# An attention and expert kernel: four banks in one ring, and two norms applied by ScalarE

## The chip, the cores and the metric

The kernel runs on one core of a Trainium2 chip. The metric is the device time of one execution in microseconds. A core has five engines that run their own instruction streams in order: TensorE (PE, matrix products), VectorE (DVE), ScalarE (ACT), GpSimd (POOL) and SyncE (SP, which issues most DMAs). They wait for one another by semaphores.

## The reference

The input x has 8 batches of 512 tokens with 128 channels. The block is causal attention with 16 heads of 8 channels, and then a mixture of 8 experts with the best two for each token; both have a layer norm ahead and a residual around them.

```python
n = layernorm(x)                                    # per token
q, k, v = split(n @ W_qkv.T + b_qkv)                # 16 heads of 8
p = softmax(causal(q @ k.T * 8 ** -0.5))
x = x + (p @ v) @ W_proj.T + b_proj
n = layernorm(x)
top, idx = top_k(n @ Wg, 2)
gate = softmax(top)
for e in range(8):                                  # only tokens that chose e count
    h = layernorm(n) * ln_w[e] + ln_b[e]
    y += (gelu(h @ fc1_w[e] + fc1_b[e]) @ fc2_w[e] + fc2_b[e]) * gate_e * alpha[e]
x = x + y
```

## The kernel before

A batch has four groups of four heads, 32 groups in all. A list `schedule`, written by tables of numbers, holds every stage of the program; each engine walks through it and issues its own part of each stage. The clock of the list is a tick: a group has 12 ticks, and one unit of its probabilities (the rows of one or two heads for 512, 384, 256 or 128 queries) belongs to each. Ticks are counted here from 0 to 11 within a group.

The stages of a group:

- `pass1` at even ticks: TensorE writes scores into one of two halves of `scores` (two banks each), VectorE takes the row maxima (L981). Pass1 m waits until the reduction m - 2 is done.
- `max_parts` and `maxT`: POOL splits the maxima, TensorE transposes them (tick 6), VectorE copies them, SP stores them into the stacked operand for the second pass.
- `pass2` at odd ticks, for two units at once: TensorE writes scores less their maximum into two banks of the ring (L706, L711), ScalarE takes the exponential of each (L854). The second pass runs 27 ticks behind the first, so tick 3 holds units 0 and 1, tick 7 units 4 and 5, and tick 1 units 10 and 11.
- `pv`: four rows of products of the probabilities with v (L725), summed in the bank `acc_bank`, at ticks 10, 2, 4 and 6. Row 0 has 512 queries and each later row 128 fewer.
- `pv_out`, `o_store`: at tick 7 ScalarE copies `acc_bank` to `oT` (L859), SP stores it. Row 0 of the next group waits for the copy.

A batch adds, once each: the norm of x (`ln_stats`, `ln_agg`, a power on POOL, `ln_apply` on VectorE at tick 6 of its group A), its transposes `xnT` at tick 8, the projections q, k and v with splits in three bf16 parts (`split`, ScalarE and POOL), the projection of the output (`proj`), the second norm z (`r_stats` to `r_z`, VectorE), `zT`, `gate`, the choice of experts (`r_top`, `r_comb`, `rank`) and the dispatch of rows by POOL.

The exponentials and all small products of TensorE share `banks`, a ring of three. It is dealt out in turn when the program is built, and the stage that used the bank last is the one that is waited for:

```python
    for i, s in enumerate(ring):
        bank_of[s] = i % RING if i <= last_pass2 else RING - 1
        used_before[s] = last_use.get(bank_of[s])
        last_use[bank_of[s]] = s
```

After attention the rows of each expert come in 39 tiles (`turn_z`, `fc1`, `fc2`, `turn_y`); there `fc2` uses `acc_bank`.

Of the kernel before, what the change touches and what calls it, by code (L numbers as in the profile page):

```python
# [9 lines left out]
ALU = mybir.AluOpType  # L10
# [26 lines left out]
PV_ORDER = tuple(sorted(range(len(ROW_END)), key=lambda row: ROW_END[row]))  # L37
PLACES = 11
LAG = 27
PV_LAG = 4  # L40
# [17 lines left out]
RING = 3  # L58
P_RING = 12
# [15 lines left out]
def build(nc, x, wqT, wkT, wvT, bq, bk, bv, wpT, bp, wg, alpha, wpack, out):  # L75
# [32 lines left out]
    for g in range(G):  # L108
# [3 lines left out]
        at(n + LAG + UNITS + PV_LAG, "pv_out", g)  # L112
        at(n + LAG + UNITS + PV_LAG, "o_store", g)
# [34 lines left out]
    schedule, unread = [], []  # L148
# [5 lines left out]
    def add(*stages):  # L154
        for s in stages:
            if s[0] in MISC:
                read_misc()
                unread.append(s)
            schedule.append(s)
# [9 lines left out]
    for n in range(END + PLACES - 3):  # L169
# [4 lines left out]
        if 0 <= n - LAG < G * UNITS and (n - LAG) % HALVES == 0:  # L174
            add(*(("pass2", n - LAG + t) for t in range(HALVES)))
# [3 lines left out]
        add(*extra.pop(n, []))  # L179
# [55 lines left out]
    with ExitStack() as ctx:  # L235
# [10 lines left out]
        acc_bank = ctx.enter_context(nc.psum_tensor("acc_bank", [P, 512], F32))  # L246
# [37 lines left out]
        ratio = sb("ratio", [P, NT])  # L284

# [91 lines left out]
        s_xn, s_z = sem("s_xn"), sem("s_z")  # L377
        s_fill = sem("s_fill")
# [71 lines left out]
        def probs_of(n):  # L450
            _, u, w, heads = unit_of(n)
            return probs[:, u, 0:len(heads) * w].rearrange("p (h w) -> p h w", w=w)
# [175 lines left out]
        def _(pe):  # L628
# [86 lines left out]
            def pv(g, row):  # L715
# [656 lines left out]
```

## Time and profile before

| | |
|---|---|
| median of 3 runs | 559.15 us (556.91 to 559.92) |
| the profiled execution | 559.13 us |
| its span, first to last instruction | 557.1 us |
| busy: PE, DVE, ACT, POOL | 456.9, 351.7, 319.0, 257.3 us |
| mean granted clock of TensorE | 0.973 |

The span is what the profile divides; some 2 us lie around it. Attention fills the first 385 us or so, and the experts the rest. Busy time alone does not name the bound: an engine that is busy for less than the whole can wait in turn for another, and the timelines show which wait ends last.

### The profile page before, as it was taken

The numbers are of one execution on the slowest core, as the hardware profiler recorded it, in microseconds if no ns is written. First come the engines' busy times: TensorE is split into PE (matmuls) and PEld (weight loads), VectorE is DVE, ScalarE is ACT, GpSimd is POOL, SyncE is SP. The second block draws the span as 40 slices with busy tenths as digits, with TensorE's granted clock in tenths as the row PEclk, the third lists the DMA queues.
The fourth block names the chain that finished last, engine by engine and source line by source line (L and its number), as shares of the span: only waits on it lengthen the run. The fifth ranks groups of instructions, "written<-read, shape, count | busy, mean of one in ns | idle before, by whom it ended". The sixth has DMA issues, their size and how long they took to land.

```text
span 557.1 us, 13806 instructions
## 1 busy us (share of the span) xinstructions
PE 456.9 (82%) x4736; PEld 285.1 (51%) x4736; DVE 351.7 (63%) x900; ACT 319.0 (57%) x693; POOL 257.3 (46%) x371
## 2 busy tenths in 40 slices
PE   3378889889888888888888888878899999999930
PEld 1234434445345444444444444334788888888920
DVE  3476856878978878877888877863254821222216
ACT  2125776666666667657657656665554555555610
POOL 5754132143544445455454352441766774454520
PEclk9998999999999999999999999997999999999975
DMA  2514024124225134234224220314895696766539
GB/s 67 129 40 111 28 82 130 63 68 133 67 70 149 63 91 139 68 92 121 85 71 113 82 88 22 95 49 145 262 313 160 196 321 215 215 187 196 159 132 328
DMA packets 54069, 71.69 MB, mean 129 GB/s; under 512 B 11889, under 2 KB 39704, under 8 KB 54000
## 3 DMA queue, kind: packets, MB, share of 16 engines
q1 hardware_dynamic: 48336, 59.48, 36.2%
q0 software_dynamic: 4512, 8.70, 4.7%
q10 hardware_dynamic: 1152, 2.62, 1.4%
q8 instruction: 39, 0.64, 0.5%
q14 instruction: 30, 0.25, 0.1%
HBM read 36.49 MB, written 20.94 MB: 103 GB/s over the span
## 4 chain that ended last, share of the span: by engine, by line
PE 61%; DVE 15%; ACT 9%; issue 6%; DMA 5%; POOL 2%; SPq 1%; ACTq 0%; POOLq 0%; DVEq 0%
PE acc_bank L725 12%; PE acc_bank L797 10%; PE scores L788 10%; PE banks L706 7%; ACT probs L854 7%; DVE row_max L981 6%; PE banks L711 5%; PE banks L651 3%; PE scores L682 3%; PE scores L687 3%; DMA y_in<-y_dram 2%; PE banks L638 2%; DVE xn L936 2%; PE banks L740 2%; PE banks L656 2%
## 5 line engine op out<-in xcount | busy, mean ns | idle before, releaser
L981 DVE TENSOR_REDUCE row_max<-scores 128x2 f32<-128x1024 f32 (+2 forms) x192 | 196.8, 1041 | 62.0 <-PE scores L687 59.7
L854 ACT ACTIVATE probs<-banks 128x512 f32<-128x512 f32 (+2 forms) x384 | 181.6, 529 | 89.2 <-PE banks L711 88.5
L725 PE MATMUL acc_bank<-probs,v 128*32 128x512 f32 (+3 forms) x1024 | 97.1, 453 | 1.5 <-issue 0.8
L884 ACT ACTIVATE hidden<-scores,w_in 128x256 f32<-128x256 f32 (+1 forms) x156 | 62.6, 456 | 62.2 <-PE scores L788 62.2
L706 PE MATMUL banks<-causal_back,select 64*128 64x128 bf16 (+1 forms) x768 | 62.2, 238 | 40.1 <-ACT probs L854 38.7
L1326 POOL DMA_INDIRECT y_dram<-y,z_in x71 | 70.0, 986 | 53.2 <-DVE y L1165 36.8
L1287 POOL DMA_INDIRECT z_dram<-z,pos x64 | 63.3, 989 | 46.9 <-DVE pos L1073 29.0
L706 PEld LDWEIGHTS banks<-causal_back,select 64*128 64x128 bf16 x768 | 24.9, 94 | 113.5 <-ACT probs L854 73.1
L682 PE MATMUL scores<-causal,select 64*128 64x128 bf16 (+1 forms) x768 | 62.7, 239 | 12.3 <-DMA stack_k<-parts 7.0
L788 PE MATMUL scores<-hdnT,w_in 128*128 128x256 f32 (+1 forms) x312 | 68.5, 362 | 1.4 <-ACT hdnT L877 0.7
L687 PE MATMUL scores<-stack_k,stack_q 64*128 64x256 bf16 (+3 forms) x512 | 69.4, 304 | 0.0
L797 PE MATMUL acc_bank<-hidden,w_in 128*128 128x256 f32 (+1 forms) x312 | 68.1, 361 | 0.0
L711 PE MATMUL banks<-stack_q,stack_k 64*128 64x256 bf16 (+3 forms) x512 | 67.9, 296 | 0.0
L788 PEld LDWEIGHTS scores<-hdnT,w_in 128*128 128x128 f32 x312 | 55.3, 190 | 8.9 <-issue 2.0
L797 PEld LDWEIGHTS acc_bank<-hidden,w_in 128*128 128x128 f32 x312 | 53.0, 190 | 5.0
L682 PEld LDWEIGHTS scores<-causal,select 64*128 64x128 bf16 x768 | 35.8, 95 | 30.3 <-DVE row_max L981 11.2
L1165 DVE TENSOR_TENSOR y<-banks,z_in 128x256 f32<-128x256 f32 (+1 forms) x39 | 15.6, 400 | 44.3 <-PE banks L805 44.2
L1159 DVE TENSOR_SCALAR yT<-acc_bank,w_in 128x256 f32<-128x256 f32 (+1 forms) x39 | 17.8, 457 | 37.2 <-PE acc_bank L797 37.1
L725 PEld LDWEIGHTS acc_bank<-probs,v 128*32 128x32 f32 x1024 | 21.3, 109 | 28.0 <-issue 24.4
L1308 POOL CAST max_parts<-row_max 128x16 bf16<-128x16 f32 x64 | 14.7, 230 | 39.4 <-DVE row_max L981 36.6
L1296 POOL TENSOR_TENSOR parts<-qk,parts 128x512 bf16<-128x512 f32 x14 | 16.2, 1156 | 26.9 <-ACT parts L837 26.9
L687 PEld LDWEIGHTS scores<-stack_k,stack_q 64*128 64x128 bf16 x512 | 27.4, 97 | 0.8
(172 smaller groups left out, 525.0 us busy)
## 6 DMA issues: line engine op xcount, KB each, us to landing
w_in<-in_wpack SPq DMA_DIRECT2D x39, 516.0 KB, 3.9
o_dram<-oT SPq DMA_DIRECT2D x32, 256.0 KB, 2.0
stack_k<-parts SPq DMA_DIRECT2D x47, 128.0 KB, 2.4
stack_q<-parts SPq DMA_DIRECT2D x45, 128.0 KB
z_in<-z_dram SPq DMA_DIRECT2D x32, 132.0 KB, 3.7
xt<-in_x SPq DMA_DIRECT2D x8, 256.0 KB, 3.9
onT<-o_dram SPq DMA_DIRECT2D x8, 256.0 KB, 3.4
o_inv<-inv_dram SPq DMA_DIRECT2D x8, 256.0 KB
```

Source lines behind the costliest of these rows:

```text
L682: pe.matmul(used[t][:, :, w - P:w], select[rows(t), step, :], causal[rows(t), step, 0:per_bank, :], start=step == 0, stop=False, skip_grou ...
L687: mm = pe.matmul(used[t][:, j, :], q[rows(t), at_head, blk * P:blk * P + P], k[rows(t), at_head, 0:w], start=False, stop=True, skip_group_ ...
L706: pe.matmul(cols[t][:, :, 0:P], select[rows(t), step, :], causal_back[rows(t), step, 0:len(heads[t]), :], start=step == 0, stop=False, ski ...
L711: mm = pe.matmul(cols[t][:, i, :], k[rows(t), at_head, blk * P:blk * P + P], q[rows(t), at_head, blk * P:T], start=False, stop=True, skip_ ...
L725: mm = pe.matmul(acc_bank[32 * h:32 * h + 32, row * P:T], v1[:, b % 2, row, HPG * hg + h, :], p, start=(row == 0), stop=(row == PV_ORDER[- ...
L788: pe.matmul(half(scores[:, k, :], i), weights(i)[:, k * P:k * P + P], hdnT[:, i % 2, 0:rows_of(i)], start=True, stop=True)\
L797: mm = pe.matmul(half(acc_bank[:, :], i), weights(i)[:, F + k * C:F + k * C + C], hidden[:, i % 2, k, 0:rows_of(i)], start=k == 0, stop=k ...
L854: act.activation(probs_of(n), columns(n), ACT.Exp, scale=SCALE).then_inc(s_exp, 1)
L884: act.activation(hidden[:, i % 2, k, 0:rows_of(i)], half(scores[:, k, :], i), ACT.Gelu_apprx_tanh, bias=aux(i, 2 + k))\
L981: dve.tensor_reduce(largest, used, AX.X, ALU.max).then_inc(s_max, 1)
L1287: pool.indirect_dma_start(out=z_dram[:, :], out_offset=bass.IndirectOffsetOnAxis(ap=pos[:, b % 2, i:i + 1], axis=0), in_=z[:, b % 2, j, n, ...
L1326: pool.indirect_dma_start(out=y_dram[:, :], out_offset=bass.IndirectOffsetOnAxis(ap=z_in[:, i % Z_RING, n, ID:ID + 1].bitcast(U32), axis=0 ...
```

## The change

It has two parts. The first: `acc_bank` is given up and the ring has four banks, of which PV of a group takes one for its sum. The four rows of PV come at four ticks in a row (2, 3, 4 and 5) and `pv_out` at tick 6. A bank is no longer dealt in turn, but by a table of how many ticks a use is held to last. The probabilities have 24 buffers in place of 12, since PV reads them later. `fc2` uses bank 2 of the ring, which is free by then.

The second: the two norms are applied by ScalarE, as an activation with a factor (the reciprocal deviation) and a shift (minus the mean times that factor) per token. VectorE only computes the shifts. Waits go with it, for buffers that are written by another engine now.

```diff
-PV_ORDER = tuple(sorted(range(len(ROW_END)), key=lambda row: ROW_END[row]))
-PV_LAG = 4
+PV_LAG = 11
+ROWS = len(ROW_END)
+HELD = {"pass2": 3, "pv": ROWS + 2}
+HELD_MISC = 2.5
...
-RING = 3
-P_RING = 12
+RING = 4
+P_RING = 2 * UNITS
...
-        at(n + LAG + UNITS + PV_LAG, "pv_out", g)
-        at(n + LAG + UNITS + PV_LAG, "o_store", g)
+        at(n + LAG + PV_LAG + ROWS, "pv_out", g)
+        at(n + LAG + PV_LAG + ROWS, "o_store", g)
...
-        pg, pu = divmod(n - LAG - PV_LAG, UNITS)
-        if 0 <= pg < G and pu in ROW_END:
-            add(("pv", pg, ROW_END.index(pu)))
+        pg, row = divmod(n - LAG - PV_LAG, UNITS)
+        if 0 <= pg < G and row < ROWS:
+            add(("pv", pg, row), tick=n)
...
-    ring = [s for s in schedule if s[0] == "pass2" or s[0] in MISC]
+    ring = [s for s in schedule if s[0] == "pass2" or s[0] == "pv" and s[2] == 0 or s[0] in MISC]
     last_pass2 = ring.index(("pass2", G * UNITS - 1))
+    free_from = [0] * RING
     for i, s in enumerate(ring):
-        bank_of[s] = i % RING if i <= last_pass2 else RING - 1
+        bank_of[s] = min(range(RING), key=lambda bank: free_from[bank]) if i <= last_pass2 else RING - 1
+        free_from[bank_of[s]] = tick_of[s] + HELD.get(s[0], HELD_MISC)
...
-        acc_bank = ctx.enter_context(nc.psum_tensor("acc_bank", [P, 512], F32))
...
+            elif before and before[0] == "pv":
+                wait(eng, s_pvout, before[1] + 1)
...
                 if row == 0:
-                    wait(pe, s_pvout, g)
+                    wait_bank(pe, ("pv", g, 0))
...
             def turn_z(i):
                 if i == 0:
                     wait(pe, s_exp, G * UNITS)
+                    wait(pe, s_pvout, G)
...
-                if g > 0:
-                    wait(act, s_pv, NT * (g - 1) + PV_ORDER.index(NT - w // P) + 1)
+                if g > 1:
+                    wait(act, s_pv, ROWS * (g - 2) + NT - w // P + 1)
...
+            def ln_apply(b, n):
+                if n == 0 and b > 0:
+                    wait_filled(act, ("xnT", b - 1))
+                wait(act, s_shift, b + 1)
+                ins = act.activation(xn[:, n, :], xt[:, NT * b + n, :], ACT.Identity, bias=shift[:, n:n + 1], scale=rstd[:, n:n + 1])
+                if n == NT - 1:
+                    ins.then_inc(s_xn, 1)
+
+            def make_z(b):
+                wait(act, s_shift_two, b + 1)
+                wait(act, s_disp[b % 2], 16 * 2 * NT * (b // 2))
+                for n in range(NT):
+                    last = act.activation(z[:, b % 2, 0, n, 0:C], xt[:, NT * b + n, :], ACT.Identity, bias=shift_two[:, n:n + 1],
+                                          scale=rstd_two[:, 0, n:n + 1])
+                last.then_inc(s_z, 1)
...
-            def normalise(dst, src, by, tiles=range(NT)):
-                for n in tiles:
-                    last = dve.tensor_scalar(dst[:, n, :], src[:, n, :], mean_var[:, n, 0:1], by[:, n:n + 1],
-                                             ALU.subtract, ALU.mult)
-                return last
+            def shift_of(dst, by):
+                return dve.scalar_tensor_tensor(dst[:, :], mean_var[:, :, 0], -1.0, by, ALU.mult, ALU.mult)
...
+                if n == 0:
+                    wait(dve, s_rstd, b + 1)
+                    wait(dve, s_xn, b)
+                    shift_of(shift, rstd[:, :]).then_inc(s_shift, 1)
...
-                normalise(z[:, b % 2, 0, :, 0:C], xt[:, NT * b:NT * b + NT, :], rstd_two[:, 0, :]).then_inc(s_z, 1)
+                wait(dve, s_z, b)
+                shift_of(shift_two, rstd_two[:, 0, :]).then_inc(s_shift_two, 1)
...
+                wait(pool, s_xn, variance_no[0] - 1)
...
+                wait(pool, s_z, b)
```

TensorE in group A, from maxT at tick 6 to the transposes of xn at tick 8, as it stood. The pair of the second pass at tick 7 is the first of the two blocks of `banks<-causal_back`.

```order
L732 MATMUL banks<-ident_b,max_parts 64x128 [waits s_mpart,s_exp,s_free]
L706 MATMUL banks<-causal_back,select 128x128 [waits s_exp]
L706 MATMUL banks<-causal_back,select 128x128 x3
L711 MATMUL banks<-stack_q,stack_k 128x384 x2
L682 MATMUL scores<-causal,select 128x2x128 [waits s_max]
L682 MATMUL scores<-causal,select 128x2x128 x3
L687 MATMUL scores<-stack_k,stack_q 128x256 x4
L638 MATMUL banks<-ident,xn 128x128 [waits s_xn,s_free]
```

The same place now. (L718 and L723 are L706 and L711 of before, L744 is L732, L650 is L638, L694 and L699 are L682 and L687.)

```order
L744 MATMUL banks<-ident_b,max_parts 64x128 [waits s_mpart,s_exp,s_free]
L718 MATMUL banks<-causal_back,select 128x128 [waits s_exp,s_pvout]
L718 MATMUL banks<-causal_back,select 128x128 x3
L723 MATMUL banks<-stack_q,stack_k 128x384 x2
L694 MATMUL scores<-causal,select 128x2x128 [waits s_max]
L694 MATMUL scores<-causal,select 128x2x128 x3
L699 MATMUL scores<-stack_k,stack_q 128x256 x4
L650 MATMUL banks<-ident,xn 128x128 [waits s_xn,s_exp,s_free]
```

The order is the same, and the pair at tick 7 has one more wait: for `s_pvout`, which the copy of `oT` raises.

ScalarE in group A, from the exponentials of ticks 1, 3 and 5 on, as it stood.

```order
L854 ACTIVATE probs<-banks 128x256 [waits s_pv,s_pass2] x2
L854 ACTIVATE probs<-banks 128x512 [waits s_pv,s_pass2] x4
L854 ACTIVATE probs<-banks 128x384 [waits s_pv,s_pass2] x2
L859 ACTIVATE oT<-acc_bank 128x512 [waits s_ostore1,s_pv]
L818 ACTIVATE xnT<-banks 128x512 [waits s_fill]
```

And now.

```order
L865 ACTIVATE probs<-banks 128x256 [waits s_pv,s_pass2] x2
L865 ACTIVATE probs<-banks 128x512 [waits s_pv,s_pass2] x4
L884 ACTIVATE xn<-xt,shift,rstd 128x128 [waits s_shift,s_fill]
L884 ACTIVATE xn<-xt,shift,rstd 128x128 [waits s_shift] x3
L870 ACTIVATE oT<-banks 128x512 [waits s_ostore1,s_pv]
L865 ACTIVATE probs<-banks 128x384 [waits s_pv,s_pass2] x2
L829 ACTIVATE xnT<-banks 128x512 [waits s_fill]
```

The copy of `oT` has moved ahead of the exponentials of tick 7 (128x384), and the four norms stand ahead of it.

ScalarE from group B into group C, from the exponentials of tick 5 to the copy of `zT`, as it stood.

```order
L837 ACTIVATE parts<-qk32 128x512 [waits s_split_q]
L837 ACTIVATE parts<-qk32 128x512 [waits s_split_k,s_free,s_stack_k2]
L854 ACTIVATE probs<-banks 128x384 [waits s_pv,s_pass2] x2
L859 ACTIVATE oT<-acc_bank 128x512 [waits s_ostore0,s_pv]
L854 ACTIVATE probs<-banks 128x384 [waits s_pv,s_pass2] x2
L854 ACTIVATE probs<-banks 128x512 [waits s_pv,s_pass2] x2
L854 ACTIVATE probs<-banks 128x256 [waits s_pv,s_pass2] x2
L818 ACTIVATE zT<-banks 128x512 [waits s_fill]
```

And now.

```order
L848 ACTIVATE parts<-qk32 128x512 [waits s_split_q]
L848 ACTIVATE parts<-qk32 128x512 [waits s_split_k,s_free,s_stack_k2]
L870 ACTIVATE oT<-banks 128x512 [waits s_ostore0,s_pv]
L865 ACTIVATE probs<-banks 128x384 [waits s_pv,s_pass2] x4
L892 ACTIVATE z<-xt,shift_two,rstd_two 128x128 [waits s_shift_two]
L892 ACTIVATE z<-xt,shift_two,rstd_two 128x128 x3
L865 ACTIVATE probs<-banks 128x512 [waits s_pv,s_pass2] x2
L865 ACTIVATE probs<-banks 128x256 [waits s_pv,s_pass2] x2
L829 ACTIVATE zT<-banks 128x512 [waits s_fill]
```

The copy of `oT` follows the two splits (L848) directly, and the four norms of z stand between the exponentials of tick 9 and those of tick 11 (128x512).

## Rows read from the trace of the kernel before

**Rows 1.** The page, its first part: busy time of each engine, share, instructions.

```profile
PE 456.9 (82%) x4736; PEld 285.1 (51%) x4736; DVE 351.7 (63%) x900; ACT 319.0 (57%) x693; POOL 257.3 (46%) x371
```

**Rows 2.** Busy time by stretch: PE, PEld, DVE, ACT, POOL, clock, DMA share, GB/s.

```profile
195.00:240.00 45.00, 38.33 (x506) 19.73 (x501) 37.11 (x95) 30.39 (x65) 22.11 (x33) 1.00 0.32 94
```

**Rows 3.** The waits, whole span: waiting line, releaser, total us, times, longest.

```profile
PE banks L706 <- ACT probs L854: 38.7, 86, 0.8
```

**Rows 4.** The chain that ended last, in order of time: start, us, what.

```profile
145.75 1.23 DVE row_max L981
...
277.34 1.23 DVE row_max L981
```

**Rows 5.** Timeline of PE, 189 to 234: start, us, line, instruction, [idle before <-releaser].

```profile
190.03 0.40 PE L706 MATMUL banks<-causal_back,select 64*128 64x256 bf16 x4 [0.46 <-ACT probs L854]
...
190.35 0.29 PE L682 MATMUL scores<-causal,select 64*128 64x128 bf16 x4
...
190.79 0.85 PE L725 MATMUL acc_bank<-probs,v 128*32 128x384 f32 x8
...
194.63 0.29 PE L706 MATMUL banks<-causal_back,select 64*128 64x128 bf16 x4 [0.45 <-ACT probs L854]
...
196.60 0.63 PE L638 MATMUL banks<-ident,xn 128*128 128x128 f32 x4 [1.08 <-DVE max_rows L987]
...
229.55 0.29 PE L706 MATMUL banks<-causal_back,select 64*128 64x128 bf16 x4 [0.46 <-ACT probs L854]
...
230.67 0.29 PE L706 MATMUL banks<-causal_back,select 64*128 64x128 bf16 x4 [0.23 <-ACT probs L854]
```

**Rows 6.** Timeline of ACT, 188 to 235.

```profile
207.97 1.16 ACT L837 ACTIVATE parts<-qk 128x512 bf16<-128x512 f32 x2
209.00 0.88 ACT L854 ACTIVATE probs<-banks 128x384 f32<-128x384 f32 x2
209.75 0.63 ACT L859 ACTIVATE oT<-acc_bank 128x512 f32<-128x512 f32 x1
210.22 0.91 ACT L854 ACTIVATE probs<-banks 128x384 f32<-128x384 f32 x2
...
228.32 1.09 ACT L854 ACTIVATE probs<-banks 128x512 f32<-128x512 f32 x2 [0.68 <-PE banks L711]
```

**Rows 7.** Timeline of DVE, 189 to 234.

```profile
195.27 1.11 DVE L936 TENSOR_SCALAR xn<-xt,mean_var,rstd 128x128 f32<-128x128 f32 x4
...
211.08 2.20 DVE L936 TENSOR_SCALAR z<-xt,mean_var,rstd_two 128x128 f32<-128x128 f32 x4
```

**Rows 8.** Groups by line and shape: count | busy us, mean ns of one | idle, releasers.

```profile
L854 ACT ACTIVATE probs<-banks 128x512 f32<-128x512 f32 x192 | 104.1, 595 | 66.0 <-PE banks L711 65.4
...
L981 DVE TENSOR_REDUCE row_max<-scores 128x4 f32<-128x512 f32 x32 | 22.0, 688 | 4.6 <-PE scores L687 3.6 <-issue 0.4
...
L877 ACT ACTIVATE hdnT<-banks,w_in 128x256 f32<-128x256 f32 x32 | 17.9, 559 | 1.9 <-PE banks L778 1.9
...
L884 ACT ACTIVATE hidden<-scores,w_in 128x128 f32<-128x128 f32 x28 | 8.0, 369 | 5.5 <-PE scores L788 5.5
...
L877 ACT ACTIVATE hdnT<-banks,w_in 128x128 f32<-128x128 f32 x7 | 3.3, 473 | 0.0
...
L1120 DVE SCALAR_TENSOR_TENSOR start_at<-ahead,region 128x8 f32<-128x8 f32 x3 | 0.5, 167 | 0.1
```

**Rows 9.** Two stretches as in rows 2, then timeline of PE, 340 to 400.

```profile
370.00:375.00 5.00, 3.58 (x52) 1.40 (x50) 4.52 (x20) 3.91 (x8) 2.03 (x2) 1.00 0.04 14
375.00:380.00 5.00, 3.95 (x28) 1.52 (x26) 0.39 (x3) 2.53 (x6) 0.00 (x0) 0.66 0.64 155
...
368.45 1.06 PE L725 MATMUL acc_bank<-probs,v 128*32 128x512 f32 x8 [0.38 <-issue]
...
376.58 1.94 PE L725 MATMUL acc_bank<-probs,v 128*32 128x512 f32 x8 [0.38 <-issue]
378.45 1.12 PE L638 MATMUL banks<-ident,z 128*128 128x128 f32 x4
```

More of the change, by code:

```diff
@@ L152, in read_misc, with add @@
             schedule.append(("read", unread.pop()))
-    def add(*stages):
+    def add(*stages, tick=0):
         for s in stages:
+            tick_of[s] = tick
             if s[0] in MISC:
@@ L174, in build @@
         if 0 <= n - LAG < G * UNITS and (n - LAG) % HALVES == 0:
-            add(*(("pass2", n - LAG + t) for t in range(HALVES)))
-        pg, pu = divmod(n - LAG - PV_LAG, UNITS)
-        if 0 <= pg < G and pu in ROW_END:
-            add(("pv", pg, ROW_END.index(pu)))
-        add(*extra.pop(n, []))
+            add(*(("pass2", n - LAG + t) for t in range(HALVES)), tick=n)
+        pg, row = divmod(n - LAG - PV_LAG, UNITS)
+        if 0 <= pg < G and row < ROWS:
+            add(("pv", pg, row), tick=n)
+        add(*extra.pop(n, []), tick=n)
     rest = sorted(extra.items())
@@ L284, in build @@
         ratio = sb("ratio", [P, NT])
+        shift = sb("shift", [P, NT])
+        shift_two = sb("shift_two", [P, NT])
         z = sb("z", [P, 2, 2, NT, ROW])
@@ L440, in over_heads, with acc @@
             return rows_of_all.rearrange("p (a t) -> p a t", a=1).broadcast_to([HALVES * MAX_ROWS, H // HALVES, T])
+        def acc(g):
+            return banks[:, bank_of[("pv", g, 0)], :]
         def misc(*stage):
@@ L451, in probs_of @@
             _, u, w, heads = unit_of(n)
-            return probs[:, u, 0:len(heads) * w].rearrange("p (h w) -> p h w", w=w)
+            return probs[:, n % P_RING, 0:len(heads) * w].rearrange("p (h w) -> p h w", w=w)
         def wait_bank(eng, stage):
@@ L724, in pv @@
                     p = probs_of(g * UNITS + u)[:, h - UNIT[u][1][0], :]
-                    mm = pe.matmul(acc_bank[32 * h:32 * h + 32, row * P:T], v1[:, b % 2, row, HPG * hg + h, :],
-                                   p, start=(row == 0), stop=(row == PV_ORDER[-1]), tile_position=(0, 32 * h))
+                    mm = pe.matmul(acc(g)[32 * h:32 * h + 32, row * P:T], v1[:, b % 2, row, HPG * hg + h, :],
+                                   p, start=(row == 0), stop=(row == ROWS - 1), tile_position=(0, 32 * h))
                 mm.then_inc(s_pv, 1)
@@ L796, in fc2 @@
                     wait(pe, s_gelu, NK * i + k + 1)
-                    mm = pe.matmul(half(acc_bank[:, :], i), weights(i)[:, F + k * C:F + k * C + C], hidden[:, i % 2, k, 0:rows_of(i)],
+                    mm = pe.matmul(half(banks[:, 2, :], i), weights(i)[:, F + k * C:F + k * C + C], hidden[:, i % 2, k, 0:rows_of(i)],
                                    start=k == 0, stop=k == NK - 1)
@@ L858, in pv_out @@
                 wait(act, s_ostore[g % 2], 16 * (g // 2))
-                act.activation(oT[:, g % 2, :], acc_bank[:, :], ACT.Copy).then_inc(s_pvout, 1)
+                act.activation(oT[:, g % 2, :], acc(g), ACT.Copy).then_inc(s_pvout, 1)
             def put_v(b):
@@ L947, in ln_apply @@
             def ln_apply(b, n):
-                if n == 0 and b > 0:
-                    wait_filled(dve, ("xnT", b - 1))
-                wait(dve, s_rstd, variance_no[0])
-                ins = normalise(xn, xt[:, NT * b:NT * b + NT, :], rstd, (n,))
-                if n == NT - 1:
-                    ins.then_inc(s_xn, 1)
+                if n == 0:
+                    wait(dve, s_rstd, b + 1)
+                    wait(dve, s_xn, b)
+                    shift_of(shift, rstd[:, :]).then_inc(s_shift, 1)
             def split(b, i, step):
@@ L1012, in make_z @@
                 wait(dve, s_rtwo, b + 1)
-                wait(dve, s_disp[b % 2], 16 * 2 * NT * (b // 2))
-                normalise(z[:, b % 2, 0, :, 0:C], xt[:, NT * b:NT * b + NT, :], rstd_two[:, 0, :]).then_inc(s_z, 1)
+                wait(dve, s_z, b)
+                shift_of(shift_two, rstd_two[:, 0, :]).then_inc(s_shift_two, 1)
                 dve.tensor_tensor(ratio[:, :], var_two[:, 0, :], rstd_two[:, 0, :], ALU.mult).then_inc(s_ratio, 1)
@@ L1057, in combine @@
                 link(dve.tensor_reduce(alpha_of[:, :, :].rearrange("p j n -> p (j n)"), by_alpha[:, :, :], AX.X, ALU.add))
+                wait(dve, s_disp[b % 2], 16 * 2 * NT * (b // 2))
                 dve.tensor_copy(z[:, b % 2, :, :, ID].bitcast(I32), token_ids[:, :, NT * b:NT * b + NT])
@@ L1158, in fc2 @@
                 wait(dve, s_ty, i - 1)
-                dve.tensor_scalar(yT[:, i % 2, 0:rows_of(i)], half(acc_bank[:, :], i), aux(i, 6), None, ALU.add).then_inc(s_yT, 1)
+                dve.tensor_scalar(yT[:, i % 2, 0:rows_of(i)], half(banks[:, 2, :], i), aux(i, 6), None, ALU.add).then_inc(s_yT, 1)
             def turn_y(i):
```

7 lines of the change are left out of this document (3 added, 4 removed).

## The prediction

> **What bounds the kernel now.** I read the page's first lines, then the waits, the busy time by stage, the chain, and last the timelines of one batch. TensorE is busy 82% of the span [rows 1], and over a stretch of 45 us in the middle of attention 38.3 us, more than any other engine [rows 2]. The wait that stands out on it is that of the second pass (L706) for exponentials (L854), which free a bank of the ring of three: 38.7 us in 86 waits [rows 3]. Attention repeats itself: the same reduction of VectorE stands in the chain at 145.75 and three batches later at 277.34, so one batch takes 131.59 / 3 = 43.86 us [rows 4].
>
> I name the four groups of such a batch A, B, C and D, and a pair of the second pass after its tick, P1, P3 to P11. The batch read here begins with pass1 of group A at 189.08 and ends at 232.94. In it TensorE waits at three kinds of places [rows 5]: before P1 of each group (four waits of 0.46 to 0.49, 190.03 is one), before P9 of B, C and D (0.53, 0.23 and 0.23; 230.67 is one), and before P7 of each group (0.45 to 0.61; 194.63 and 229.55 are two). Besides, the transposes of xn wait 1.08 at 196.60 for VectorE. The sum is near 6 us of 43.86. VectorE and ScalarE are never late by themselves in steady state; they wait for TensorE.
>
> **The ring.** The fourth bank is no bank more: PV gives up its own and takes one of the ring from tick 2 until its copy. The banks are fixed when the program is built, and the order shows which wait each use has. P1 and P9 no longer need the exponentials of the pair just ahead. I count these waits as gone: 4 x 0.47 + 0.53 + 2 x 0.23 = 1.9 + 1.0 us a batch.
>
> P7 however gets the bank that PV has just used, so it now waits for the copy of oT as well. The copy itself comes behind the two exponentials of P5, because ScalarE runs in order. In D the exponentials of P5 end at 228.32 + 1.09 = 229.41 and P7 starts 0.14 later, at 229.55 [rows 5, 6]. The copy takes 210.22 - 209.75 = 0.47 in a row of activations [rows 6], so P7 comes 0.47 later. TensorE has nothing to do in that time: pass1 of tick 6, PV's last row and maxT lie ahead of P7 in both kernels, and behind it wait pass1 of tick 8, P9 and all that VectorE and ScalarE take from them. Four groups: **+1.9**.
>
> **Group A, the norm of xn.** Its four activations stand between the exponentials of P5 and that copy, and they wait for VectorE's shift, which stands where xn stood. VectorE came to xn at 195.27, behind its reductions [rows 7]. From there: shift 0.17 (the 128x8 operation of the same kind took 0.167), 0.1 to hand over, four norms, copy 0.47, 0.14 to TensorE. For a norm the nearest row is the activation with scale and bias from memory on 128 columns, 0.473 [rows 8]; two activations in a row overlap by 0.10 (2 x 0.595 against 1.09), so four take 0.47 + 3 x 0.37 = 1.58. P7 then starts at 195.27 + 0.17 + 0.1 + 1.58 + 0.47 + 0.14 = 197.73 in place of 194.63 [rows 5]: 3.10, of which 0.47 is counted already, so **+2.6**. The wait of 1.08 at the transposes of xn goes, as they come after P7. I bound a norm by 0.369 below (one operand from memory) and 0.559 above (256 columns) [rows 8]: four take 1.2 or 1.9. The Trainium skill (ScalarE: Activation LUTs, Rules for kernel authors) puts additions and multiplications on VectorE rather than ScalarE; the trace agrees, with four tiles of xn in 1.11 there. From the figures of the same page for an activation with two pointer operands I estimate four in a row at 1.64, by which the sum would be 0.1 a batch higher.
>
> **Group B, two splits.** ScalarE's two splits (L837) also lie between the exponentials of P5 and the copy. They take 209.00 - 207.97 = 1.03 [rows 6], and P7 of B waits them out: **+1.0**.
>
> **Group C, the norm of z.** The four norms of z now stand on ScalarE ahead of the exponentials of P11, and they wait for a shift that VectorE makes behind the reduction of tick 10. PV's row 0 of C takes the bank that the first of these exponentials frees. Counted from the end of the reduction of tick 8, for which pass1 of tick 0 waits: TensorE has pass1, P1 and pass1 to do, 0.14 + 0.44 + 0.32 + 0.44 = 1.34 by the starts at 190.03, 190.35 and 190.79 [rows 5], until it stands at PV. The other way is the reduction 0.6 (its row has 0.688 with its start), shift and hand-over 0.27, norms 1.58, exponential 0.6 [rows 8], 0.14 = 3.2. I take **+1.7**.
>
> **New small waits.** Without the old waits TensorE reaches pass1 of tick 0 sooner than VectorE has reduced tick 8 (0.4 in B and D); the ring's choice puts P11 of C behind the copy of v (0.5), and PV or q behind a single exponential or copy (0.2 each). No row shows them. Nothing if the other engines catch up, 2.3 if all occur; I take **+1.6**.
>
> **What costs nothing.** VectorE loses 1.11 + 2.20 us a batch [rows 7], but TensorE did not wait for it save at xn. The 24 buffers of probs, the moved wait on the dispatch, two waits on POOL and fc2's other bank are all met long before. SP now stores oT ahead of the row maxima; P3, which needs these, comes some 8 us behind P7.
>
> **The sum.** A batch: 1.9 + 2.6 + 1.0 + 1.7 + 1.6 - 1.9 - 1.0 - 1.1 = +4.8. Six batches have A, B and C beside PV: +28.8. Outside them: seven more groups like D at +0.4, the norm of batch 0 at the start +0.7, the norms of z of the last two batches +1.5, and in the last two groups, which have no pass1, -2.4 as their waits at P1 and P9 go: +2.6. That is +31.4.
>
> **The clock.** Near the end of attention the granted clock fell: TensorE was busy 3.58 of 5 us from 370 to 375, and 0.66 was granted from 375 to 380; PV's row 0 took 1.94 in place of 1.06 and four transposes 1.12 in place of 0.63 [rows 5, 9]. With what follows I take 1.5 for a fall to the lower level (1.2 of 2.4 GHz). Before P7 of A TensorE will now wait about 3.5 us at a time, longer than any of its waits ahead of that fall. I count three falls in six batches, +4.5; the bounds are none and two a batch (A and B), 18. The Trainium skill (TensorE: Matmul & The Clock Gate, HAM oscillation) warns that a wait that returns in each round of a loop can drop the clock in each round. No stretch of this trace has such a round.
>
> The profiled execution took 559.13 (span 557.1), and the median of the runs shown is 559.15. 559.13 + 31.4 + 4.5 = **595**. With norms at 0.369, no small waits and no fall a batch costs +2.4, and the time is 576; with norms at 0.559, all small waits and twelve falls 617. That is the forecast's own range.
>
> **Rivals.**
> - Clock in every batch: it falls in A and B of all six, 559.13 + 31.4 + 18 = 609. For it: the long waits. Against it: [rows 2] grant full clock through 45 us with a busy share of 85%, though TensorE waits in every group there. 0.15.
> - Faster: the ring's waits go, and the copy is no wait. Then a batch gives back 4.0, pays 0.8 in small waits, and the time is 559 - 6.5 x 3.2 = 538. It decides at P7 of C and D: ScalarE would have to finish the copy 0.95 us sooner, when TensorE has done maxT. Against it: the exponentials of P5 start right behind P5's matmuls [rows 5, 6], and nothing makes those earlier. 0.14.
> - No change (within 0.5%, 2.8 us, about what a measurement of this kernel can tell): the idle time at P7 is given back at P9 to P3, as ScalarE and VectorE catch up meanwhile. 559. 0.06.
> - A smaller loss, 562 to 576: part of it is given back so. 0.08. Above 617: 0.05.
>
> The forecast itself, 576 to 603, has 0.52. Slower is then 0.80, same 0.06, faster 0.14. The range 558 to 617 leaves out faster (0.14), a little of no change, and the top.
>
> **What would show it.** In the profile after: P7 released by the copy of oT, with idle time of about 0.95 in C and D, 2 in B and 3.5 in A; PV's row 0 of C waiting for an exponential about 1.7; no waits at P1 and P9; a period near 48.7; the granted clock below 1 in some batches. If P7 is released by an exponential with 0.5, if ScalarE's norms take under 0.3 each, or if the period falls below 43.86, the prediction is wrong.

## The result: 9% slower, and the profile after

| | before | after |
|---|---|---|
| median of 10 runs | 559.05 us (555.59 to 561.74) | 611.35 us (609.36 to 614.33) |
| ratio, 95% interval | | 1.0933 [1.0903, 1.0964] |
| the profiled execution, its span | 559.13, 557.1 us | 610.46, 608.6 us |
| mean granted clock of TensorE | 0.973 | 0.928 |

The forecast was 595 with a range of 558 to 617. The direction came as forecast, and so did the waits; the loss by TensorE's clock was put far too low, and 16 us are missing from the sum.

The page's first part, which answers to [rows 1]:

```profile
PE 480.7 (79%) x4736; PEld 291.5 (48%) x4736; DVE 334.6 (55%) x852; ACT 343.0 (56%) x757; POOL 256.4 (42%) x371
```

TensorE runs the same 4736 matmuls, and they take 23.8 us longer (480.7 against 456.9). Matmuls that are the same in both take longer by the clock (their ends are modelled, so a small part may be how they are cut up by waits). So about 23.8 of the 51.5 us of span are clock, and the other 27.7 are time in which TensorE does nothing. (The mean granted clock of the kernel before lies between 0.946 and 0.978 from one execution to the next, so a difference of a few us between two profiles would say nothing.) To see where they lie, the span is cut at three works of TensorE that stand in both programs: the transposes of xn of the fourth batch, those of z of the fifth, and the first tile of the experts. The two middle stretches of before (columns as in [rows 2]):

```profile
108.88:302.14 193.26, 166.95 (x2172) 85.60 (x2172) 157.97 (x388) 129.11 (x273) 91.56 (x140) 1.00 0.33 95
302.14:385.90 83.76, 70.23 (x915) 35.34 (x912) 59.79 (x184) 52.81 (x113) 31.48 (x48) 0.96 0.26 79
```

The same two of after:

```profile
115.24:342.14 226.90, 181.66 (x2165) 88.91 (x2164) 148.71 (x362) 143.35 (x310) 91.55 (x140) 0.93 0.29 82
342.14:436.58 94.44, 74.88 (x924) 37.25 (x920) 58.86 (x184) 55.49 (x121) 32.40 (x49) 0.89 0.22 67
```

The length of a stretch less its busy PE is TensorE's idle time. So read, all four stretches are:

| stretch | longer by | of it PE busy (clock) | of it PE idle |
|---|---|---|---|
| start | 6.4 | 2.4 | 3.9 |
| the regular batches | 33.6 | 14.7 | 18.9 |
| the last batches | 10.7 | 4.7 | 6.0 |
| experts | 0.8 | 2.0 | -1.2 |

So the granted clock, 1.00 through the regular batches of before, is 0.93 there now. The period, by the reduction that [rows 4] show, is now 51.2 us (43.86 before). From the chain of after:

```profile
247.07 1.23 DVE row_max L1003
298.28 1.23 DVE row_max L1003
```

What TensorE waits for, which answers to [rows 3]:

```profile
PE banks L718 <- ACT oT L870: 44.9, 30, 3.2
PE banks L737 <- ACT probs L865: 14.0, 8, 2.4
PE banks L718 <- ACT probs L865: 4.7, 2, 4.5
```

Of the 38.7 us for exponentials 4.7 are left, 4.5 of them in one wait near the end, and 44.9 us for the copy of oT stand in their place: 30 waits at P7. TensorE's timeline of one batch, from P7 of A to pass1 in D, answers to [rows 5]:

```profile
268.07 0.28 PE L718 MATMUL banks<-causal_back,select 64*128 64x128 bf16 x4 [3.18 <-ACT oT L870]
...
269.46 1.11 PE L650 MATMUL banks<-ident,xn 128*128 128x128 f32 x4
...
283.32 0.28 PE L718 MATMUL banks<-causal_back,select 64*128 64x128 bf16 x4 [1.93 <-ACT oT L870]
...
289.06 1.93 PE L737 MATMUL banks<-probs,v 128*32 128x512 f32 x8 [2.37 <-ACT probs L865]
290.93 1.12 PE L650 MATMUL banks<-ident,z 128*128 128x128 f32 x4
...
297.35 0.29 PE L718 MATMUL banks<-causal_back,select 64*128 64x128 bf16 x4 [0.76 <-ACT oT L870]
...
300.39 0.40 PE L718 MATMUL banks<-causal_back,select 64*128 64x256 bf16 x4 [0.34 <-ACT v L877]
...
302.17 0.28 PE L694 MATMUL scores<-causal,select 64*128 64x128 bf16 x4 [0.52 <-DVE row_max L1003]
```

P7 waits 3.18 in A, 1.93 in B and 0.76 in C and D. PV's row 0 of C waits 2.37 for the exponential behind the norms of z. The waits at P1 and P9 are gone, and so is the one for xn. But the transposes of xn and of z, 0.63 and 0.66 before, take 1.11 and 1.12: half the clock, 1.2 of 2.4 GHz. All five transposes of xn from 115 on, and the five of z up to 342, are like that. ScalarE in A and C, as in [rows 6]:

```profile
265.89 1.65 ACT L884 ACTIVATE xn<-xt,shift,rstd 128x128 f32<-128x128 f32 x4 [0.78 <-DVE shift L962]
267.44 0.57 ACT L870 ACTIVATE oT<-banks 128x512 f32<-128x512 f32 x1
...
281.62 1.16 ACT L848 ACTIVATE parts<-qk 128x512 bf16<-128x512 f32 x2
282.66 0.61 ACT L870 ACTIVATE oT<-banks 128x512 f32<-128x512 f32 x1
...
286.84 1.65 ACT L892 ACTIVATE z<-xt,shift_two,rstd_two 128x128 f32<-128x128 f32 x4 [1.39 <-DVE shift_two L962]
```

Four norms take 1.65 both times. The copy of oT, on which P7 depends, starts as the norms (or the splits) end, each time.

The clock around these waits, in stretches of 3 us (columns as in [rows 2]):

```profile
266.00:269.00 3.00, 0.93 (x12) 0.64 (x14) 0.00 (x0) 2.30 (x6) 2.08 (x3) 0.87 0.43 145
269.00:272.00 3.00, 3.00 (x25) 1.82 (x22) 1.37 (x2) 1.92 (x5) 0.00 (x0) 0.56 0.31 100
...
281.00:284.00 3.00, 1.07 (x19) 0.69 (x17) 1.60 (x8) 2.46 (x6) 1.13 (x1) 1.00 0.00 0
...
287.00:290.00 3.00, 0.94 (x8) 0.23 (x8) 2.21 (x2) 2.99 (x8) 0.63 (x3) 0.78 0.71 187
290.00:293.00 3.00, 3.00 (x26) 1.09 (x18) 0.00 (x0) 0.92 (x2) 0.00 (x0) 0.65 0.28 82
```

Behind the wait of 3.18 (A) and that of 2.37 (C) the clock falls; behind that of 1.93 (B) it doesn't. All five regular batches show the same.

### The profile page after: what moved, and what is told of

The parts are those of the page before. It is cut to its first block, busy times and chain, and to the rows that moved or that the text cites. A ratio compares the mean times of both kernels' runs of the same rounds, so it can differ in the third digit from the quotient of the medians.

```text
span 608.6 us, 13841 instructions
## 1 busy us (share of the span) xinstructions
PE 480.7 (79%) x4736; PEld 291.5 (48%) x4736; DVE 334.6 (55%) x852; ACT 343.0 (56%) x757; POOL 256.4 (42%) x371
## 4 chain that ended last, share of the span: by engine, by line
PE 60%; ACT 13%; DVE 12%; issue 6%; DMA 5%; POOL 2%; SPq 1%; ACTq 0%; POOLq 0%; DVEq 0%
PE banks L737 14%; PE banks L808 9%; PE scores L801 8%; PE banks L718 5%; DVE row_max L1003 5%; PE scores L694 4%; PE banks L723 4%; ACT probs L865 4%; PE scores L699 4%; PE banks L663 3%; ACT oT L870 3%; PE banks L650 3%; ACT xn L884 2%; DMA y_in<-y_dram 2%; ACT z L892 2%
## 5 line engine op out<-in xcount | busy, mean ns | idle before, releaser
L865 ACT ACTIVATE probs<-banks 128x512 f32<-128x512 f32 (+2 forms) x384 | 175.6, 526 | 92.4 <-PE banks L723 91.1
L737 PE MATMUL banks<-probs,v 128*32 128x512 f32 (+3 forms) x1024 | 102.0, 476 | 15.1 <-ACT probs L865 14.0
L718 PE MATMUL banks<-causal_back,select 64*128 64x128 bf16 (+1 forms) x768 | 64.1, 246 | 52.6 <-ACT oT L870 44.9
L694 PE MATMUL scores<-causal,select 64*128 64x128 bf16 (+1 forms) x768 | 65.5, 251 | 17.6 <-DVE row_max L1003 8.8
L718 PEld LDWEIGHTS banks<-causal_back,select 64*128 64x128 bf16 x768 | 28.2, 96 | 106.9 <-ACT oT L870 46.6
L723 PE MATMUL banks<-stack_q,stack_k 64*128 64x256 bf16 (+3 forms) x512 | 71.2, 314 | 0.0
L699 PE MATMUL scores<-stack_k,stack_q 64*128 64x256 bf16 (+3 forms) x512 | 71.1, 317 | 0.0
L808 PE MATMUL banks<-hidden,w_in 128*128 128x256 f32 (+1 forms) x312 | 69.0, 364 | 0.0
L694 PEld LDWEIGHTS scores<-causal,select 64*128 64x128 bf16 x768 | 30.4, 98 | 55.3 <-issue 32.2
L808 PEld LDWEIGHTS banks<-hidden,w_in 128*128 128x128 f32 x312 | 53.7, 193 | 5.2
L737 PEld LDWEIGHTS banks<-probs,v 128*32 128x32 f32 x1024 | 22.0, 111 | 50.4 <-issue 25.9
L1182 DVE TENSOR_SCALAR yT<-banks,w_in 128x256 f32<-128x256 f32 (+1 forms) x39 | 17.8, 457 | 37.2 <-PE banks L808 37.1
L699 PEld LDWEIGHTS scores<-stack_k,stack_q 64*128 64x128 bf16 x512 | 27.3, 102 | 2.8
```

The lines of the kernel that those rows point to most:

```text
L694: pe.matmul(used[t][:, :, w - P:w], select[rows(t), step, :], causal[rows(t), step, 0:per_bank, :], start=step == 0, stop=False, skip_grou ...
L699: mm = pe.matmul(used[t][:, j, :], q[rows(t), at_head, blk * P:blk * P + P], k[rows(t), at_head, 0:w], start=False, stop=True, skip_group_ ...
L718: pe.matmul(cols[t][:, :, 0:P], select[rows(t), step, :], causal_back[rows(t), step, 0:len(heads[t]), :], start=step == 0, stop=False, ski ...
L723: mm = pe.matmul(cols[t][:, i, :], k[rows(t), at_head, blk * P:blk * P + P], q[rows(t), at_head, blk * P:T], start=False, stop=True, skip_ ...
L737: mm = pe.matmul(acc(g)[32 * h:32 * h + 32, row * P:T], v1[:, b % 2, row, HPG * hg + h, :], p, start=(row == 0), stop=(row == ROWS - 1), t ...
L808: mm = pe.matmul(half(banks[:, 2, :], i), weights(i)[:, F + k * C:F + k * C + C], hidden[:, i % 2, k, 0:rows_of(i)], start=k == 0, stop=k ...
```

## The experiments

All times are compared with runs of the kernel before on the same chip. "Change" is the changed kernel, and what follows is the edit made to it; "ring alone" leaves the norms on VectorE.

| kernel | median, us | ratio to before, 95% interval | PE busy, span |
|---|---|---|---|
| before | 559.05 | 1 | 456.9, 557.1 |
| the change | 611.35 | 1.0933 [1.0903, 1.0964] | 480.7, 608.6 |
| ring of four alone | 560.14 | 1.0025 [1.0001, 1.0048] | 459.2, 557.8 |
| norms on ScalarE alone, old ring | 582.98 | 1.0429 [1.0372, 1.0486] | 465.5, 582.2 |
| change, copy of oT first in its tick | 588.62 | 1.0521 [1.0473, 1.0569] | 472.0, 587.5 |
| change, PV's bank held a tick longer | 580.96 | 1.0386 [1.0328, 1.0444] | 472.3, 579.1 |
| change, z back on VectorE | 584.62 | 1.0445 [1.0400, 1.0489] | 471.7, 582.2 |
| change, xn back on VectorE | 589.17 | 1.0534 [1.0494, 1.0574] | 468.9, 585.0 |
| change, z of the last two batches on VectorE | 601.17 | 1.0754 [1.0708, 1.0800] | 475.2, 599.1 |
| ring alone, bank held and copy first | 549.47 | 0.9825 [0.9789, 0.9861] | 455.4, 544.8 |
| ring alone, bank held | 548.18 | 0.9827 [0.9778, 0.9875] | 456.8, 545.9 |
| change, bank held and copy first | 578.69 | 1.0367 [1.0335, 1.0399] | 468.6, 576.5 |

The theory: the change loses where ScalarE, which runs in order, has other work ahead of the instruction that frees TensorE's next bank, and the waits that come of it cost again by the clock. The rival causes were the ring itself, the time that ScalarE needs for the norms wherever they stand, and a single late norm that decides alone. PE busy and span are those of one profiled execution of each.

### The two parts by themselves

The ring alone: VectorE applies both norms, as before, and everything else is the change.

```diff
+            def normalise(dst, src, by, tiles=range(NT)):
...
-                    shift_of(shift, rstd[:, :]).then_inc(s_shift, 1)
+                ins = normalise(xn, xt[:, NT * b:NT * b + NT, :], rstd, (n,))
...
-                shift_of(shift_two, rstd_two[:, 0, :]).then_inc(s_shift_two, 1)
+                normalise(z[:, b % 2, 0, :, 0:C], xt[:, NT * b:NT * b + NT, :], rstd_two[:, 0, :]).then_inc(s_z, 1)
```

> The ring of four with PV in it, and both norms back on VectorE. Theory (each half is cheap, the loss comes from the norms standing ahead of what the ring waits for): P7 waits for the copy of oT about 0.95 in A, C and D and 2 in B, the waits at P1 and P9 are gone, no wait of over 2 us and no fall of the clock in a batch; a batch of 44 to 45.5, time 564 (556 to 572). Rival, the ring with PV in it is the loss by itself: 595 to 611. Rival, the norms are the loss by themselves: below 556, as the waits of the old ring are gone.

Measured: 560.14. What the ring takes away at P1 and P9 it puts back at P7. The trace's waits, then P7 of A and B with the transposes behind them:

```profile
PE banks L715 <- ACT oT L867: 30.6, 30, 1.9
```

```profile
194.54 0.29 PE L715 MATMUL banks<-causal_back,select 64*128 64x128 bf16 x4 [0.76 <-ACT oT L867]
195.84 0.66 PE L647 MATMUL banks<-ident,xn 128*128 128x128 f32 x4 [0.41 <-DVE max_rows L995]
208.75 0.28 PE L715 MATMUL banks<-causal_back,select 64*128 64x128 bf16 x4 [1.93 <-ACT oT L867]
213.22 0.63 PE L647 MATMUL banks<-ident,z 128*128 128x128 f32 x4
...
252.83 0.39 PE L715 MATMUL banks<-causal_back,select 64*128 64x128 bf16 x4 [1.93 <-ACT oT L867]
```

30.6 us of waits for the copy, about 1.0 each, in place of the 38.7 of [rows 3]. The wait of B, 1.93, is there without the norms: it is the two splits. The transposes run at full clock. One fall is left in the regular batches, behind the wait of 1.93 at 252.83 (0.58 granted from 252 to 256); behind the same wait at 208.75 the clock stays full (1.00 from 208 to 212).

The norms alone: the old ring of three with `acc_bank`, PV's old ticks, and the norms on ScalarE.

```diff
-RING = 4
-P_RING = 2 * UNITS
+RING = 3
+P_RING = 12
...
-        bank_of[s] = min(range(RING), key=lambda bank: free_from[bank]) if i <= last_pass2 else RING - 1
+        bank_of[s] = i % RING if i <= last_pass2 else RING - 1
```

> The norms on ScalarE, and the old ring of three with PV's own bank. Theory: the exponentials of P7 in A and of P11 in B come behind the norms, +0.65 and +0.8 a batch, and late in attention the norm of z holds up exponentials about 5 us once; no wait of over 2 us in a batch, no fall of the clock there; time 574 (566 to 582). Rival, the norms are the loss by themselves: 595 to 611. Rival, the ring is the loss by itself: 559 to 562.

Measured: 582.98, just above the expected band. The transposes of xn come to wait 1.79 for the norm (1.08 before), P1 of C waits 1.48 for an exponential behind the norm of z (0.46 before), and a wait of 3.53 stands once at the end of attention. PV's row 0 behind the transposes runs at half clock (1.93 in place of 1.06) in four of the five regular batches, which the expectation left out.

```profile
205.59 0.63 PE L641 MATMUL banks<-ident,xn 128*128 128x128 f32 x4 [1.79 <-ACT xn L876]
207.62 1.93 PE L728 MATMUL acc_bank<-probs,v 128*32 128x512 f32 x8
```

So the ring alone costs about nothing (+0.25%), the norms alone 4.3%, and together they cost 9.3%. On the new ring the same norms cost more than twice what they cost on the old one.

### What stands ahead of the hand-over

Two edits of one line leave the norms on ScalarE and change only how PV's bank is handed over. In the first the copy of oT stands first in its tick, ahead of norms and splits:

```diff
-        add(*extra.pop(n, []), tick=n)
+        add(*sorted(extra.pop(n, []), key=lambda s: s[0] not in ("pv_out", "o_store")), tick=n)
```

> The changed kernel, with the copy of oT as the first stage of its tick: ahead of the four norms of xn in A and of one of the two splits in B. Theory: P7 of A waits 0.95 in place of 3.2, of B 1.4 in place of 1.9; the transposes of xn then wait about 1.9 for the norms, and C is as it was; the clock may stay up in A. Time 592 (583 to 603). Rival, the norms cost by their time on ScalarE wherever they stand: 608 to 612.

Measured: 588.62, near the expected value. The waits for the copy, 44.9 us in the change, are:

```profile
PE banks L718 <- ACT oT L870: 27.3, 30, 1.4
```

P7 waits 0.76 in A and 1.41 in B. The order of a few instructions on ScalarE is worth 23 us. Not all of it is the copy's: PV's row 0 of C, which the expectation left as it was, waits 1.78 in place of 2.37, as VectorE's shift of z takes 0.22 in place of 0.81 there (see the last section), and the clock falls behind that wait in one of five batches only. In the second the table says that PV holds its bank one tick longer, so that P7 is dealt another:

```diff
-HELD = {"pass2": 3, "pv": ROWS + 2}
+HELD = {"pass2": 3, "pv": ROWS + 3}
```

> The changed kernel, with PV's bank held for one tick more in the table of the ring. P7 then gets the two banks of P5, and P9 the bank that PV gave up. Theory: P7 waits about 0.5 for exponentials in each group, the copy is waited for at P9 alone, by 0.3 or less in C and D, 1 in B, 2 in A behind the transposes of xn; C is as it was. Time 588 (580 to 600). Rival, the loss is the norms' time on ScalarE: 608 to 612.

Measured: 580.96, at the lower end of the expected band. The waits for the copy have all but gone:

```profile
PE banks L718 <- ACT oT L870: 3.8, 6, 0.6
```

A number in a table is worth 30 us. The transposes of xn now wait 1.62 for the norms. PV's row 0 of C still waits 2.18, but the clock falls behind that in one of the five batches only (all five in the change), so part of the 30 us is clock that the edit did not aim at.

### Each norm by itself

In the changed kernel, z goes back to VectorE (`make_z` of ScalarE left out, VectorE's line of before put in again), and xn stays.

> The changed kernel with the norm of z applied by VectorE again (the norm of xn stays on ScalarE). Theory: in each batch this takes away the wait of PV's row 0 in C (2.37 before, most of it for the four norms; about 1.7) and the fall of the clock there (1.4), and at the end of attention the wait of 4.47 for the last norm of z and the half clock behind it (about 6): 611 - 6 x 3.1 - 6 = 586, 578 to 595. Granted clock: one fall in each batch left, in A. Rival 1, the two norms share one cause and one late norm is enough for the whole loss: 603 to 612. Rival 2, the norm of z costs only its own wait and the falls belong to A alone: about 595 to 600, with PV's row 0 of C still at 1.9.

Measured: 584.62. The clock falls in A alone; in C the transposes of z are back at 0.63, and PV does not wait:

```profile
212.51 0.30 PE L718 MATMUL banks<-causal_back,select 64*128 64x128 bf16 x4 [3.17 <-ACT oT L870]
213.91 1.11 PE L650 MATMUL banks<-ident,xn 128*128 128x128 f32 x4
...
232.22 0.63 PE L650 MATMUL banks<-ident,z 128*128 128x128 f32 x4
```

The other way round, xn goes back to VectorE and z stays:

> The changed kernel with the norm of xn applied by VectorE again (the norm of z stays on ScalarE). Theory: P7 of A waits about 0.9 instead of 3.18 (2.2 less) and the clock keeps full speed there (1.6); the transposes of xn wait some of their 1.1 again: 611 - 6 x (2.2 + 1.6 - 0.5) = 591, 584 to 598. The transposes of xn take 0.6 instead of 1.11; the fall in C stays. Rival 1 (one late norm is enough): 603 to 612. Rival 2, the fall in A is not due to the wait of 3.18 but to the bunching of the waits in each group: the granted clock in A stays below 1 and the time is about 600.

Measured: 589.17. Now the clock falls in C alone, in four of the five regular batches:

```profile
201.50 0.66 PE L650 MATMUL banks<-ident,xn 128*128 128x128 f32 x4 [0.41 <-DVE max_rows L1017]
...
220.16 1.64 PE L737 MATMUL banks<-probs,v 128*32 128x512 f32 x8 [2.37 <-ACT probs L865]
221.73 1.12 PE L650 MATMUL banks<-ident,z 128*128 128x128 f32 x4
```

Each fall goes with its own norm, and neither norm is needed for the other's. The prices add up: with xn alone 4.5%, with z alone 5.3%, each over a ring that costs 0.25%, make 9.5%; both cost 9.3%. Without z on ScalarE PE's busy time is 9.0 us less, of 26.4 us of span; without xn 11.8 of 23.6. So in these profiles the clock is a third of what z costs and half of what xn costs.

### The last norms of z

z of the last two batches alone goes back to VectorE; the six others stay on ScalarE.

> The changed kernel with the norm of z applied by VectorE in the last two batches alone, whose norms stand outside the period of a batch. Theory: VectorE still comes late to it, behind its table building, but the exponentials no longer stand behind it on ScalarE, so the wait of 4.47 before the second pass and the half clock that follows go: 611 - 6 = 605, 601 to 608, with the period of a batch still 51.2. Rival: the end of attention is set by the table building itself and the time stays within 2 us of the changed kernel, 609 to 613.

Measured: 601.17, at the edge of the expected band; the span is 9.5 us shorter, 5.5 of it PE busy. The reason stands in the trace of the changed kernel. VectorE comes to the shift of the seventh batch behind some seven us of building tables for the experts (L1108 to L1177); first VectorE, then ScalarE, then TensorE:

```profile
418.31 0.18 DVE L1177 CAST table<-table_f 128x34 int32<-128x34 f32 x1
418.40 0.15 DVE L962 SCALAR_TENSOR_TENSOR shift_two<-mean_var,rstd_two 128x4 f32<-128x4 f32 x1
```

```profile
418.60 1.65 ACT L892 ACTIVATE z<-xt,shift_two,rstd_two 128x128 f32<-128x128 f32 x4 [3.97 <-DVE shift_two L962]
```

```profile
420.87 0.40 PE L718 MATMUL banks<-causal_back,select 64*128 64x128 bf16 x4 [4.47 <-ACT probs L865]
```

Behind the wait of 4.47 TensorE has half the clock, 0.59 granted from 420 to 440. With the norm on VectorE these waits shrink, and the transposes of z take 0.63:

```profile
417.51 0.29 PE L718 MATMUL banks<-causal_back,select 64*128 64x128 bf16 x4 [1.40 <-ACT oT L870]
418.97 0.63 PE L650 MATMUL banks<-ident,z 128*128 128x128 f32 x4 [0.73 <-ACT probs L865]
```

With no norm on ScalarE ahead of them, the exponentials for which TensorE waited no longer wait for VectorE.

### A version faster than both

The ring of four without the norms, with the bank held longer and the copy first, by the two edits shown above:

> The ring of four alone (norms on VectorE), with PV's bank held one tick longer in the table, so that P7 gets another bank than the one PV used, and the copy of PV's sum ahead of the other stages of its tick. Theory: the old waits at P1 and P9 are gone as in the ring of four alone, and its waits of about 1.0 at P7 for the copy (30.6 us in 30) go too: 560 - 30 x 0.5 to 560 - 30 x 0.9, so 533 to 548, say 545, faster than before by 2 to 4%. Rival 1: the time saved before P7 is waited for in the second pass of the next ticks, where VectorE's reductions or ScalarE's exponentials end at the same time as before: 554 to 561. Rival 2: the held bank makes other uses share one bank in turn and the time is above 562.

Measured: 549.47, 1.75% faster than the kernel before, which lies between the expectation and its first rival. The longest wait for an exponential is 0.9, and the copy is no wait any more. The wait, then the transposes of xn and of z:

```profile
PE banks L715 <- ACT probs L862: 13.6, 38, 0.9
```

```profile
190.20 0.63 PE L647 MATMUL banks<-ident,xn 128*128 128x128 f32 x4 [0.95 <-DVE max_rows L995]
...
207.30 0.63 PE L647 MATMUL banks<-ident,z 128*128 128x128 f32 x4 [0.77 <-DVE z L944]
```

The rest of what was hoped for is waited for elsewhere: the transposes of xn and of z now wait for VectorE, 0.95 and 0.77 (0.41 and nothing with the ring alone). The same without the copy first:

> The ring of four with norms on VectorE and PV's bank held one tick longer, but the copy of PV's sum where the change put it in its tick, behind the other stages. Theory: once P7 gets another bank, nothing that TensorE needs soon stands behind the copy, so its place in the tick is worth little: 550, 546 to 555, and no waits of P7 for the copy. Rival: the early copy is what gives the gain, and without it the time is near that of the ring of four alone, 557 to 562.

Measured: 548.18, the same within the intervals. The held bank is the whole gain; once P7 has another bank, the copy's place in its tick is worth nothing that these runs can tell. Last, both edits with the norms on ScalarE:

> The changed kernel with both edits: PV's bank held one tick longer and the copy ahead of its tick, with both norms on ScalarE. It is the last faster kernel with the norms moved. Theory: the norms cost most where TensorE waits for a bank that stands behind them; here only the transposes of xn (1.6 a batch), PV's row 0 of C (about 2, with the clock) and the late norm of z (about 6) are left, so 549 + 6 x (1.6 - 0.9 + 0.8 + 2 + 1.4) + 6 = 584 at most, and some less where the clock holds: 570 to 586. Rival 1: ScalarE's norms cost only through the copy and with that gone the time is that of the kernel without them, 548 to 556. Rival 2: both edits change nothing beyond the held bank alone, 579 to 583.

Measured: 578.69. That rules out the first rival. It lies in the band of the theory, and 0.3 us below that of the second rival, which is less than its own runs differ by (578.22 to 579.58), so it doesn't tell these two apart. With the hand-over out of the way, the norms on ScalarE still cost 29 us (549.47 to 578.69): the transposes of xn wait 1.62 for them in each batch, PV's row 0 of C 2.19.

## Why the prediction was right in part

- **P7 waits for the copy.** Right in place and size: forecast 0.95 in C and D, 2 in B and 3.5 in A; measured 0.76, 1.93 and 3.18. The two edits of the hand-over change what the copy stands behind and which bank P7 gets, and these waits go from 44.9 us to 27.3 and 3.8: this is their cause.
- **The waits at P1, P9 and xn go.** Right; none is left in the batch.
- **The norms.** Taken at 0.473 each and 1.58 for four; measured 0.481 and 0.482, and 1.65. The estimate that the prediction made from the Trainium skill (ScalarE: Activation LUTs, What ACT_TABLE_LOAD costs) was 1.64, and this trace agrees with it.
- **PV's row 0 of C.** Forecast 1.7 (its own two terms give 3.2 - 1.34 = 1.9), measured 2.37. TensorE's side came near: the reduction of tick 8 ends at 284.25 + 1.23 = 285.48, and TensorE stands at PV 1.2 later (289.06 less 2.37 is 286.69). ScalarE's side was too short: PV starts 3.6 after that end, not 3.2. The term that was mis-sized is VectorE's shift: 0.27 was counted with the hand-over, and from the end of the next reduction (286.07) to the first norm (286.84) it took 0.77, as the shift took 0.81 in place of 0.17. The rows stand in the last section.
- **New small waits.** Forecast 1.6; measured 0.34 behind the copy of v and 0.52 for a reduction, 0.9.
- **The sum of the waits** came to +4.8 a batch; measured, idle time rose by 18.9 in the stretch that held 193.26 / 43.86 = 4.4 batches of before, 4.3 a batch. Over the span the forecast was 31.4 and the idle time rose by 27.7. The period, put near 48.7, came to 51.2, 7.3 more than before; in the 51.2 us from 242.0 on, 3.2 of these are TensorE's busy time (41.02, against 37.81 in the batch of before).
- **The clock: this step failed.** It was given as "three falls in six batches, +4.5"; measured, 23.8. The price of a fall was right: 14.7 us over ten falls in the regular batches, 1.5 each. The count was wrong: two in every regular batch; the other 9.1 us lie at the start, in the last batches and in the experts. Their places were half wrong too: the bound was drawn up with A and B, but behind B's wait of 1.93 the clock stayed full, and the second fall came in C, where PV's 2.37 and the transposes behind it are. The rival with a fall in A and B of all six batches (609, chance 0.15) comes nearest to the time, with one of its two places wrong.
- The argument against that rival was the full clock in [rows 2] through many waits. But those waits were of 1.08 at most, so they say nothing about waits of 2 to 3. The rows that could speak were [rows 9], where the clock had fallen without a wait of TensorE as long as those forecast. No row told one batch from another, so a half had no ground: none and all were the two cases to weigh. The Trainium skill (TensorE: Matmul & The Clock Gate, HAM oscillation) warns of a wait that returns in each round of a loop and drops the clock in each; the trace of the changed kernel agrees, with transposes at 1.11 and 1.12 in all five regular batches. In other runs here the same wait cost the clock in some batches only.
- **Outside the batches** the norms of z of the last two batches were put at 1.5. Moving them back took 9.5 us from the span, 4.0 of it idle time and 5.5 clock. The step priced the norm as in a regular batch and did not look at what VectorE does there ahead of it. The rest of that term was not measured by itself.
- **The total.** Of 51.5 us of span, 35.9 were forecast: 19.3 too few for the clock, 3.7 too many for the waits. That 611 still lies inside 558 to 617 is in part luck: the top of that range was reached with twelve falls in A and B, norms of 0.559 and every small wait, and what came was ten falls in A and C in the regular batches, norms of 0.48 and 0.9 of 2.3 us of small waits.

The rival of 538 has a true core. The gain that it saw is in the ring, and about half of it is had (549) once P7 doesn't depend on the copy.

## What to carry to other kernels

A buffer that is given back by an in-order engine comes back only when all that stands ahead of the giving instruction is done: before moving work to that engine, list what stands behind it there, and who waits for that. Busy time of the bounding engine that grows with the same instructions is its clock; a new wait that comes once in each round of a loop is priced with the fall behind it, with every round as the upper bound. The last rounds of a loop are read by themselves, since other work stands beside them.

## What the runs showed of the hardware that was not expected

- The same wait can cost the clock in one batch and not in the next. In the kernel with both edits and the norms on ScalarE, PV's row 0 of C waits 2.19 and 2.18 in two batches in a row:

```profile
220.62 1.93 PE L737 MATMUL banks<-probs,v 128*32 128x512 f32 x8 [2.19 <-ACT probs L865]
...
268.44 1.07 PE L737 MATMUL banks<-probs,v 128*32 128x512 f32 x8 [2.18 <-ACT probs L865]
```

  With xn back on VectorE, PV's row 0 of C waits 2.31 to 2.38 in five batches in a row, and PV then takes 1.06, 1.53, 1.64, 1.76 and 1.88. With the ring alone the wait of 1.93 was followed by half clock in one batch of five. So the length of a wait alone does not decide it. What does is not settled by these runs.
- The shift of z, 128x4, took VectorE 0.81 us where the same operation for xn took 0.15. It stands on the path to PV's row 0. VectorE's rows, then POOL's:

```profile
265.63 0.15 DVE L962 SCALAR_TENSOR_TENSOR shift<-mean_var,rstd 128x4 f32<-128x4 f32 x1
...
284.25 1.82 DVE L1003 TENSOR_REDUCE row_max<-scores 128x4 f32<-128x1024 f32 x2 [1.35 <-PE scores L699]
285.99 0.81 DVE L962 SCALAR_TENSOR_TENSOR shift_two<-mean_var,rstd_two 128x4 f32<-128x4 f32 x1
```

```profile
285.64 1.14 POOL L1321 TENSOR_TENSOR qk<-qk,parts 128x512 f32<-128x512 f32 x1
```

  The shift ends (286.80) as POOL's operation ends (286.78). It does so in each regular batch of six kernels here, and its length follows how much of POOL's operation is left when it starts: 1.12 us with both edits and the norms on ScalarE, 0.81 in the change, 0.51 with the old ring, 0.22 with the copy first. In the last three batches of the change no such operation of POOL runs beside it, and it takes 0.15 or 0.16. So it waits for POOL's operation, as far as these rows tell; no run moved that operation by itself.
